# Latent attention with a soft mixture of experts: the order of the rotary fetches, their buffers, and one place in TensorE's order

## The chip, the cores and the metric

The kernel runs on one core of a Trainium2 chip. The metric is the device time of one execution in microseconds (us). Before the change it is 936.66 us, the median of three runs (935.01 to 938.88). TensorE multiplies matrices (PE in the profile), VectorE is DVE, ScalarE is ACT, GpSimd is POOL. SP issues nearly all transfers, in the order of the program; ACT issues a few small ones.

## What is computed

One transformer layer on 16 sequences of 256 tokens of width 128: attention with latent keys and values and rotary parts, then a soft mixture of 64 experts. The change touches the attention alone. Cut to what matters:

```python
kv_c = x @ W_kv                      # 32 wide, then RMS-normalised
q_c = x @ W_q                        # 64 wide
k_content, q_content = heads(kv_c @ W_kdec, 8), heads(q_c @ W_qdec, 8)
k_rope, q_rope = heads(x @ W_krope, 32), heads(q_c @ W_qrope, 32)
q_rope, k_rope = _apply_rope(q_rope, cos, sin), _apply_rope(k_rope, cos, sin)
q = concatenate([q_content, q_rope]); k = concatenate([k_content, k_rope])
attn = softmax(causal(einsum('bhqd,bhkd->bhqk', q, k) * scale))
out = einsum('bhqk,bhkd->bhqd', attn, v)          # 16 heads
```

## The kernel before

**Steps and slots.** The function `attention_and_dispatch` writes one program for each engine, and each is a loop over steps `k` from -3 to 17. In a full step (`k` from 0 to 14) the engines work on several sequences at once: step `k` takes the first scores of sequence `k`, the second scores and weighted sums of sequence `k - 1` (and the beginning of `k`), the rotary projections of `k + 1` and `k + 2`, and the output of `k - 2`. A step has eight slots, `s` from 0 to 7, and every engine goes through its list slot by slot. Nothing is scheduled by a planner: the order is the order in the code, an engine waits on semaphores, and what stands behind a waiting instruction on the same engine waits too.

**Scores are made twice.** `queries_by_keys` (L1177, L1181) makes the scores with the mask, of which DVE takes row maxima (`maxima`, L899). PE turns the maxima (`turn_maxima`, L1211), ACT copies them to `mT` (L632) and itself issues the 4 KB transfer that puts them into row 120 of the queries' stack `qs` (L635). `keys_by_queries` (L1165) then makes the transposed scores with the maxima already subtracted, ACT takes their exponential to `pt` (L616), POOL masks it (L494), and PE multiplies it with the values (`weigh`, L1195). Each sequence has two turns of maxima, for heads 0 to 7 and heads 8 to 15 (a half each): `keys_by_queries` waits for the first in slot 6 and for the second in slot 2 of the next step. The list `LATE` names the slots in which the next rotary projection (`next_chunk`, L1150) stands ahead of `keys_by_queries`; elsewhere it stands behind.

**Rotary parts go through memory.** A projection is multiplied with cosines and sines by DVE (`prod`, L916) and summed by POOL (`rot`, L503). ACT rounds the sum to 16 bits (`rotary_hi`, `rh`, L623), POOL takes the rest (`rest`, `rl`, L511). SP sends each to memory (`send_hi`, `send_lo`, L384, 128 KB each), and `fetch` brings both back in the layout of the stacks `ks` (keys) and `qs` (queries), with heads side by side (L404, 128 KB each). There are two sides (keys 0, queries 1) and two halves, so four pairs of sends in a step, and two fetches. A fetch is six rotary transfers, each behind a wait for the send it reads, and then six content transfers of 32 KB (L413). `rh` and `rl` have one buffer for each side, so `rotary_hi` and `rest` wait until the send of the half before has landed (`hi_out`, `lo_out`).

**SP's order in a step:** for the first half the sends, with the two content sends (L422) between them, then `fetch` of that half; then the sends of the second half and its `fetch`. **ACT's order over the border of a step:** exponentials of slot 7, values (L724), `rotary_hi` of the keys' first half, the second maxima (L632, L635), the copy `cf` of the content projection (L653), the normalised input (L641), exponentials of slot 0. PE's rotary projection of slot 0 waits for `cf`, since both use one bank.

Of the kernel before, what the change touches and what calls it, by code (L numbers as in the profile page):

```python
# [21 lines left out]
F16 = mybir.dt.float16  # L22
# [4 lines left out]
BATCH, T, D = 16, 256, 128  # L27
# [18 lines left out]
def wait(eng, sem, value):  # L46

    if isinstance(value, int) and value <= 0:
        return
    eng.wait_ge(sem, value)  # L50
# [61 lines left out]
def attention_and_dispatch(nc, outer, x, w_qkv, w_k, w_q, w_kcv, w_qc, g_kv, w_o, phi_t, phi_b,  # L112
# [3 lines left out]
    with ExitStack() as stack, ExitStack() as first:  # L116
        def sb(name, shape, dt=F32):
            return first.enter_context(nc.sbuf_tensor(name, shape, dt))
# [4 lines left out]
        def sem(name):  # L123
            return stack.enter_context(nc.semaphore(name))
# [37 lines left out]
        latents = sb("latents", [128, 4, T], F32R)  # L162
        lq, lkv = ([latents[:, 2 * n + i, :] for i in range(2)] for n in range(2))
        rot = [sb(f"rot{i}", [128, 2 * T]) for i in range(2)]
        rh = [sb(f"rh{i}", [128, 2 * T], F16) for i in range(2)]
        rl = [sb(f"rl{i}", [128, 2 * T], F16) for i in range(2)]

        cf = sb("cf", [128, 2 * T])
        ch, cl = sb("ch", [128, 2 * T], F16), sb("cl", [128, 2 * T], F16)
# [1 line left out]
        qs = [sb(f"qs{i}", [128, HEADS, T], F16) for i in range(2)]  # L171
        ks = [sb(f"ks{i}", [128, HEADS, T], F16) for i in range(2)]
# [78 lines left out]
        proj_done, proj_read = sem("proj_done"), sem("proj_read")  # L251
        content_hi, content_lo, content_out = sem("content_hi"), sem("content_lo"), sem("content_out")
        rope_sum, rope_hi, rope_lo = sem("rope_sum"), sem("rope_hi"), sem("rope_lo")
        hi_out, lo_out = [sem("hi_out0"), sem("hi_out1")], [sem("lo_out0"), sem("lo_out1")]
        stack_in = [[sem(f"stack_in{half}{i}") for i in range(2)] for half in range(2)]
        rows_done, max_read, mx_ready = sem("rows_done"), sem("max_read"), sem("mx_ready")
        mT_ps, mT_ready, m_in = sem("mT_ps"), sem("mT_ready"), sem("m_in")
# [74 lines left out]
            return (-1, s + 2) if s < 6 else (0, s - 6)  # L332


        LATE = (2, 6)


        def unit_heads(u):
# [9 lines left out]
        def phi_chunk(k, s):  # L348
            return PHI_AT.index((k, s)) if (k, s) in PHI_AT else None
# [3 lines left out]
        with nc.Block() as block:  # L353
            @block.sync
            def _(sp):
# [19 lines left out]
                def step(k, par, has):  # L375
                    nxt = 1 - par

                    def rope_at(p, side, part):
                        return rope_d[p, side, part].rearrange("p n -> (p n)").rearrange(
                            "(e r g n) -> e r g n", e=2, r=ROPE, g=GROUPS)  # L380


                    def send(p, half, side, buf, part, sent):
                        sp.dma_start(rope_at(p, side, part)[half].rearrange("r g n -> g r n"),  # L384
                                     buf[:, :]).then_inc(sent, 16)

                    def send_hi(b, p, half, side):
                        wait(sp, rope_hi, 4 * b + 2 * half + side + 1)
                        send(p, half, side, rh[side], 0, hi_out[side])

                    def send_lo(b, p, half, side):
                        wait(sp, rope_lo, 4 * b + 2 * half + side + 1)
                        send(p, half, side, rl[side], 1, lo_out[side])

                    def fetch(b, p, half):
                        heads = slice(8 * half, 8 * half + 8)
                        arrived = stack_in[half][p]
                        for side, dst, rows in ((0, ks[p], ((0, 64), (32,))),
                                                (1, qs[p], ((0, 32), (64,)))):
                            for part, out_done in ((0, hi_out), (1, lo_out)):  # L400
                                wait(sp, out_done[side], 16 * (2 * b + half + 1))
                                src = rope_at(p, side, part)[half]
                                for r in rows[part]:
                                    sp.dma_start(dst[r:r + 32, heads, :].rearrange(  # L404
                                                     "p h t -> p (h t)"),
                                                 src.rearrange("r g n -> r (g n)")
                                                 ).then_inc(arrived, 16)
                        wait(sp, content_out, 32 * (b + 1))
                        for side, dst, parts in ((0, ks[p], (0, 1, 0)), (1, qs[p], (0, 0, 1))):
                            for i, part in enumerate(parts):  # L410
                                src = content_d[p, part].rearrange("p n -> (p n)").rearrange(
                                        "(s e d n) -> s e d n", s=2, e=2, d=HD)[1 - side, half]
                                sp.dma_start(dst[96 + 8 * i:104 + 8 * i, heads, :].rearrange(  # L413
                                                 "p h t -> p (h t)"),
                                             src).then_inc(arrived, 16)

                    if has[1]:
                        send_lo(k + 1, nxt, 0, 0)
                        send_hi(k + 1, nxt, 0, 1)
                        wait(sp, content_lo, k + 2)  # L420
                        for part, buf in ((0, ch), (1, cl)):
                            sp.dma_start(content_d[nxt, part].rearrange("p n -> (p n)").rearrange(  # L422
                                             "(s p t) -> p s t", s=2, p=128),
                                         buf[:, :].rearrange("p (s t) -> p s t", s=2)
                                         ).then_inc(content_out, 16)
                        send_lo(k + 1, nxt, 0, 1)
                        if k == -1:
                            sp.wait_ge(filled, 2)
                            sp.wait_ge(filled_late, 2)
                        wait(sp, st_done, 8 * (k - 1) + 4)  # L430
                        fetch(k + 1, nxt, 0)
                        send_hi(k + 1, nxt, 1, 0)
                        send_lo(k + 1, nxt, 1, 0)
                    if has[1]:
                        send_hi(k + 1, nxt, 1, 1)
                        send_lo(k + 1, nxt, 1, 1)
                        wait(sp, st_done, 8 * k)
                        fetch(k + 1, nxt, 1)
                    if has[2]:
                        send_hi(k + 2, par, 0, 0)  # L440
                    if k == 0:
                        sp.wait_ge(weights_ready, 1)
                        sp.dma_start(raw[:, :], phi_t).then_inc(phi_in, 16)
                        sp.dma_start(bias[:, :], phi_b.unsqueeze(0)).then_inc(phi_in, 16)
                    if k == BATCH:
                        sp.wait_ge(phi_ps, 4)
                        sp.dma_start(raw[0:ROWS, HALF:], c_dshift).then_inc(shift_in, 16)
                steps(step)
                sp.wait_ge(xT2l_ready, BATCH)
                sp.dma_start(same[:, :], c_same).then_inc(c_in, 16)  # L450
# [9 lines left out]
            def _(pool):  # L460
# [20 lines left out]
                def step(k, par, has):  # L481
# [25 lines left out]
                    def rest(b, side, half):  # L507
                        turn = 4 * b + 2 * half + side
                        wait(pool, rope_hi, turn + 1)
                        wait(pool, lo_out[side], 16 * (2 * b + half))  # L510
                        pool.tensor_tensor(rl[side][:, :], rot[side][:, :], rh[side][:, :],  # L511
                                           ALU.subtract).then_inc(rope_lo, 1)

                    if k == -2:
# [50 lines left out]
            def _(act):  # L565
# [41 lines left out]
                def step(k, par, has):  # L607
# [11 lines left out]
                    def rotary_hi(b, side, half):  # L619
                        turn = 4 * b + 2 * half + side  # L620
                        wait(act, rope_sum, turn + 1)
                        wait(act, hi_out[side], 16 * (2 * b + half))
                        act.activation(rh[side][:, :], rot[side][:, :],  # L623
                                       ACT.Copy).then_inc(rope_hi, 1)


# [18 lines left out]
                    for s in range(8):  # L645
# [74 lines left out]
                        if s == 7 and has[1]:  # L720
                            wait(act, v_ps, k + 2)
                            wait(act, pv_done, 4 * k)
                            for c in range(2):
# [3 lines left out]
                                                         h=8)[:, :, c], ACT.Copy)  # L727
# [3 lines left out]
                        j = phi_chunk(k, s)  # L731
# [320 lines left out]
            def _(pe):  # L1052
# [70 lines left out]
                def step(k, par, has):  # L1123
# [96 lines left out]
                    def next_chunk(s):  # L1220
                        lead, m = AT_SLOT[s]
                        if has[lead]:
                            if (k, s) == (-2, 4):
                                pe.wait_ge(wk_ready, 1)
                            if (k, s) == (-2, 6):
                                pe.wait_ge(wq_ready, 1)
                            project(k + lead, (par + lead) % 2, m)

                    for s in range(8):
# [9 lines left out]
                        if s == 0 and has[1]:  # L1239
# [3 lines left out]
                            project(k + 1, 1 - par, CONTENT)  # L1243
                        if s not in LATE:
                            keys_by_queries(s)
# [15 lines left out]
                        if s != 0:  # L1261
                            next_chunk(s)
                        if s in LATE:
                            keys_by_queries(s)
# [440 lines left out]
```

## Time and profile before

| | |
|---|---|
| median of three runs | 936.66 us |
| the profiled execution | 941.09 us, its span 939.4 us, granted clock 0.983 |
| busy in the span | PE 853.4 (91%), DVE 744.0 (79%), ACT 439.3 (47%), POOL 415.5 (44%) |
| full attention steps, `k` = 0 to 14 | 39.76 to 405.09 us of the span |
| busy in these 365.33 us | PE 317.10, DVE 259.53, POOL 255.42, ACT 210.75 us |
| the 16 DMA engines there | 0.49 busy, 140 GB/s |
| after that | last steps of attention, experts, output: no fetch of the stacks |

The profile is one execution. Its page gives busy times and the costliest groups; the views asked of the trace are busy times of a stretch, who waited for whom, and instructions in order of time. A row of the last kind reads: start, duration, engine, line, operation, what it writes and reads, count of merged instructions, and in brackets the idle time of the engine just before and what ended it. SPq and ACTq are the queues on which SP and ACT issue transfers; their durations are those of issuing, not of the data's way.

### The profile page before, as it was taken

What the parts mean: (1) busy time and instruction counts of PE and PEld (TensorE: products, weight loads), DVE (VectorE), ACT (ScalarE), POOL (GpSimd) and SP (SyncE); (2) the same over time, 40 slices, a digit from 0 to 9 for tenths busy, and PEclk for the clock granted to TensorE, in tenths of its full rate; (3) what the DMA queues carried; (4) which work ended last, traced back from release to release, by engine and by line L of the source; (5) the groups of instructions that cost most, each with busy time, mean ns of one, the idle gap of its engine ahead of it and who ended that gap; (6) DMA issues with size and microseconds to landing.
All of it is one profiled execution on the core that took longest, in us unless ns stands there. A gap on an engine that the chain in (4) does not pass through costs nothing. (4 is left out here: it accounts for less than half of the span.)

```text
span 939.4 us, 17383 instructions
## 1 busy us (share of the span) xinstructions
PE 853.4 (91%) x6404; PEld 616.8 (66%) x6404; DVE 744.0 (79%) x1068; ACT 439.3 (47%) x891; POOL 415.5 (44%) x409
## 2 busy tenths in 40 slices
PE   3778889888888888888999999999999999999987
PEld 3666777777777777656566666666566766667753
DVE  6466777777777777555999999999967888988884
ACT  3434666656656566545333333333364444444420
POOL 4656777777777677623555544455510000000000
PEclk9779999999999999999999999999999999999999
DMA  6445444444444444430071000000000000000000
GB/s 164 125 128 170 137 139 142 140 137 141 139 142 139 137 137 138 139 101 1 1 197 32 1 1 1 0 1 1 1 1 1 1 12 12 12 11 1 12 11 23
DMA packets 50990, 66.46 MB, mean 71 GB/s; under 512 B 6745, under 2 KB 39865, under 8 KB 50777
## 3 DMA queue, kind: packets, MB, share of 16 engines
q1 hardware_dynamic: 50010, 65.08, 24.6%
q8 instruction: 52, 0.85, 0.4%
q10 hardware_dynamic: 896, 0.26, 0.2%
q14 instruction: 32, 0.26, 0.1%
HBM read 42.12 MB, written 23.07 MB: 69 GB/s over the span
## 5 line engine op out<-in xcount | busy, mean ns | idle before, releaser
L477 POOL TENSOR_TENSOR e<-e,rden_d 128x1024 f32<-128x1024 f32 x64 | 122.6, 1915 | 120.5 <-DVE rden_d L834 120.5
L616 ACT ACTIVATE pt<-score 128x768 f32<-128x768 f32 x128 | 103.4, 808 | 101.9 <-PE score L1165 91.0
L899 DVE TENSOR_REDUCE mx<-score 128x6 f16<-128x768 f32 x128 | 122.5, 957 | 22.3 <-PE score L1181 22.2
L916 DVE TENSOR_TENSOR prod<-sums,rope 128x512 f32<-128x512 f32 x128 | 87.8, 686 | 56.0 <-PE sums L1150 55.4
L1110 PE MATMUL sums<-e,xn 128*128 128x512 f32 x256 | 121.1, 594 | 1.1 <-DVE raw L870 0.8
L599 ACT ACTIVATE e<-score 128x1024 f32<-128x1024 f32 x64 | 65.5, 1023 | 100.2 <-PE score L1095 100.2
L511 POOL TENSOR_TENSOR rl<-rot,rh 128x512 f16<-128x512 f32 x64 | 74.2, 1159 | 75.1 <-DMA rope_d<-rl 72.6
L494 POOL TENSOR_SCALAR_AFFINE_SELECT pt<-pt 128x512 f32<-128x512 f32 x128 | 80.7, 636 | 45.5 <-ACT pt L616 45.4
L1165 PE MATMUL score<-qs,ks 128*128 128x128 f16 x768 | 65.5, 222 | 22.6 <-DMA qs<-mT 18.3
L839 DVE TENSOR_REDUCE md<-score 128x32 f32<-128x1024 f32 x64 | 78.2, 1222 | 6.0 <-PE score L1086 5.6
L503 POOL TENSOR_TENSOR rot<-prod 128x512 f32<-128x512 f32 x64 | 81.7, 1276 | 0.5 <-DVE prod L916 0.5
L1177 PE MATMUL score<-mask,identb 128*128 128x256 bf16 x256 | 72.2, 282 | 10.6 <-DMA qs<-content_d 6.1
L1181 PE MATMUL score<-ks,qs 120*128 120x128 f16 x768 | 80.5, 222 | 0.0
L854 DVE TENSOR_REDUCE den_d<-e 128x32 f32<-128x1024 f32 x64 | 77.0, 1202 | 0.5 <-ACT e L599 0.5
L848 DVE TENSOR_REDUCE mc<-score 128x32 f32<-128x1024 f32 x64 | 74.3, 1162 | 0.0
L1110 PEld LDWEIGHTS sums<-e,xn 128*128 128x128 f32 x256 | 47.6, 189 | 40.0 <-issue 32.1
L1181 PEld LDWEIGHTS score<-ks,qs 120*128 120x128 f16 x768 | 66.2, 99 | 3.9
L1165 PEld LDWEIGHTS score<-qs,ks 128*128 128x128 f16 x768 | 45.7, 98 | 32.2 <-issue 20.1
L623 ACT ACTIVATE rh<-rot 128x512 f16<-128x512 f32 x64 | 40.4, 632 | 52.8 <-DMA rope_d<-rh 42.5
L1483 ACT ACTIVATE ec<-lg_c 128x512 f32<-128x512 f32 x64 | 38.3, 598 | 48.3 <-PE lg_c L1580 48.3
L1150 PE MATMUL sums<-xTh,high 128*128 128x256 f32 x128 | 43.7, 341 | 17.5 <-ACT cf L653 15.2
L1195 PE MATMUL sums<-pt,vp 128*32 128x128 f32 x1536 | 55.3, 277 | 2.0 <-POOL pt L494 1.9
(228 smaller groups left out, 2061.0 us busy)
## 6 DMA issues: line engine op xcount, KB each, us to landing
ks<-rope_d SPq DMA_DIRECT2D x96, 128.0 KB
qs<-rope_d SPq DMA_DIRECT2D x96, 128.0 KB
rope_d<-rh SPq DMA_DIRECT2D x64, 128.0 KB
rope_d<-rl SPq DMA_DIRECT2D x64, 128.0 KB
ks<-content_d SPq DMA_DIRECT2D x96, 32.0 KB
qs<-content_d SPq DMA_DIRECT2D x96, 32.0 KB
content_d<-ch SPq DMA_DIRECT2D x16, 128.0 KB, 4.3
content_d<-cl SPq DMA_DIRECT2D x16, 128.0 KB, 6.0
```

What stands on the lines that cost most here:

```text
L477: pool.tensor_tensor(w, w, rden_d[:, u % 2, :].unsqueeze(2) .broadcast_to([128, HALF_E, SLOTS]), ALU.mult).then_inc(scaled, 1)
L494: pool.affine_select(out=diag, in_=diag, compare_op=ALU.is_ge, fill=0.0, base=0, pattern=[[0, 4], [1, 128]], channel_multiplier=-1).then_i ...
L503: pool.tensor_tensor(rot[side][:, :].rearrange("p (c t) -> p c t", c=2), prod[side][:, :, 0, :], prod[side][:, :, 1, :], ALU.add).then_inc ...
L616: act.activation(pt[:, (u // 2) % 2, at:at + 2, :], score[:, 0:2, 0:384], ACT.Exp, scale=SCALE).then_inc(exp_done, 1)
L839: dve.tensor_reduce(md[:, 0:HALF_E], lg.rearrange("p (n s) -> p n s", s=SLOTS), AX.X, ALU.max).then_inc(md_ready, 1)
L848: dve.tensor_reduce(mc[:, t, :] if rnd == 0 else mc2[:, :], lg.rearrange("p (n s) -> p s n", s=SLOTS), AX.X, ALU.max).then_inc(mc_read, 1)
L854: dve.tensor_reduce(den_d[:, :], e[:, (u - 1) % 4, :].rearrange("p (n s) -> p n s", s=SLOTS), AX.X, ALU.add).then_inc(den_sum, 1)
L899: dve.tensor_reduce(mx[:, half, :, at:at + 3:2].rearrange("p b e -> p e b"), score[:, 2:4, 0:384].rearrange("p e (b t) -> p e b t", b=3), ...
L916: dve.tensor_tensor(prod[side][:, c % 2], proj_of(9 * b + m).rearrange("p (a t) -> p a t", a=2), rope[:, :, :], ALU.mult).then_inc(proj_re ...
L1110: ins = pe.matmul(sums[:, 512 * j:512 * j + 512], xn2[:, v, 0:D], e[:, (u - 3) % 4, 512 * j:512 * j + 512], start=(v == 0), stop=(v == TIL ...
L1165: ins = pe.matmul(score[:, e, at:at + 128], ks[p][:, h, 128 * i:128 * i + 128], qs[p][:, h, 128 * j:128 * j + 128], start=True, stop=True)
L1181: ins = pe.matmul(bank[:, at:at + 128], qs[par][0:120, h, 128 * i:128 * i + 128], ks[par][0:120, h, 128 * j:128 * j + 128], start=False, s ...
```

## The change

Three edits. First, `fetch` issues the six content transfers ahead of its last rotary transfer, the queries' rests (`rotated(1, 1)`), and no longer behind it. Second, `rh` and `rl` get a buffer for each side and half, four of each in place of two, with a semaphore each; `rotary_hi` and `rest` now wait for the send of the same half of the sequence before. Third, `LATE` is `(6,)`: in slot 2 `keys_by_queries` stands ahead of the rotary projection.

```diff
-        rh = [sb(f"rh{i}", [128, 2 * T], F16) for i in range(2)]
-        rl = [sb(f"rl{i}", [128, 2 * T], F16) for i in range(2)]
+        rh = [[sb(f"rh{i}{j}", [128, 2 * T], F16) for j in range(2)] for i in range(2)]
+        rl = [[sb(f"rl{i}{j}", [128, 2 * T], F16) for j in range(2)] for i in range(2)]
...
-        LATE = (2, 6)
+        LATE = (6,)
...
-                            for part, out_done in ((0, hi_out), (1, lo_out)):
-                                wait(sp, out_done[side], 16 * (2 * b + half + 1))
...
+                        def rotated(side, part):
+                            out_done = (hi_out, lo_out)[part][side][half]
+                            wait(sp, out_done, 16 * (b + 1))
...
+                        rotated(0, 0)
+                        rotated(0, 1)
+                        rotated(1, 0)
                         wait(sp, content_out, 32 * (b + 1))
...
+                        rotated(1, 1)
...
-                        wait(pool, lo_out[side], 16 * (2 * b + half))
+                        wait(pool, lo_out[side][half], 16 * b)
...
-                        wait(act, hi_out[side], 16 * (2 * b + half))
-                        act.activation(rh[side][:, :], rot[side][:, :],
+                        wait(act, hi_out[side][half], 16 * b)
+                        act.activation(rh[side][half][:, :], rot[side][:, :],
```

SP's order in a fetch of the first half and the sends behind it, before. In brackets stand the semaphores an instruction waits for; `hi_out0` is the keys' side, `lo_out1` the queries' rests.

```order
L404 DMA ks1<-rope_d 32x2048 [waits hi_out0,st_done]
L404 DMA ks1<-rope_d 32x2048
L404 DMA ks1<-rope_d 32x2048 [waits lo_out0]
L404 DMA qs1<-rope_d 32x2048 [waits hi_out1]
L404 DMA qs1<-rope_d 32x2048
L404 DMA qs1<-rope_d 32x2048 [waits lo_out1]
L413 DMA ks1<-content_d 8x2048 [waits content_out]
L413 DMA ks1<-content_d 8x2048 x2
L413 DMA qs1<-content_d 8x2048 x3
L384 DMA rope_d<-rh0 4x32x512 [waits rope_hi]
L384 DMA rope_d<-rl0 4x32x512 [waits rope_lo]
```

The same place of SP's order after the change; the second digit of a buffer or semaphore is the half.

```order
L408 DMA ks1<-rope_d 32x2048 [waits hi_out00,st_done]
L408 DMA ks1<-rope_d 32x2048
L408 DMA ks1<-rope_d 32x2048 [waits lo_out00]
L408 DMA qs1<-rope_d 32x2048 [waits hi_out10]
L408 DMA qs1<-rope_d 32x2048
L420 DMA ks1<-content_d 8x2048 [waits content_out]
L420 DMA ks1<-content_d 8x2048 x2
L420 DMA qs1<-content_d 8x2048 x3
L408 DMA qs1<-rope_d 32x2048 [waits lo_out10]
L386 DMA rope_d<-rh01 4x32x512 [waits rope_hi]
L386 DMA rope_d<-rl01 4x32x512 [waits rope_lo]
```

The six content issues moved ahead of the one transfer that waits for the queries' rests; the sends of the next half still follow the fetch.

PE's order in slot 2 of a full step is the other place. Before:

```order
L1181 MATMUL score<-ks1,qs1 128x128 x3
L1150 MATMUL sums<-latents,high 128x256 [waits proj_read]
L1150 MATMUL sums<-latents,low 128x256
L1150 MATMUL sums<-latents,high 128x256
L1150 MATMUL sums<-latents,low 128x256
L1165 MATMUL score<-qs0,ks0 128x128 [waits m_in,exp_done]
L1165 MATMUL score<-qs0,ks0 128x128 x5
L1195 MATMUL sums<-pt,vp0 32x128 [waits masked]
```

The same slot after:

```order
L1189 MATMUL score<-ks1,qs1 128x128 x3
L1173 MATMUL score<-qs0,ks0 128x128 [waits m_in,exp_done]
L1173 MATMUL score<-qs0,ks0 128x128 x5
L1158 MATMUL sums<-latents,high 128x256 [waits proj_read]
L1158 MATMUL sums<-latents,low 128x256
L1158 MATMUL sums<-latents,high 128x256
L1158 MATMUL sums<-latents,low 128x256
L1203 MATMUL sums<-pt,vp0 32x128 [waits masked]
```

In 14 steps the six transposed score products, with their wait for the maxima's transfer (`m_in`), moved ahead of the four products of the projection.

## Rows read from the trace of the kernel before

**Rows 1.** 15 full steps: us; busy PE, PEld, DVE, ACT, POOL; clock; DMA share; GB/s.

```profile
39.76:405.09 365.33, 317.10 (x4051) 264.32 (x4052) 259.53 (x531) 210.75 (x484) 255.42 (x288) 0.98 0.49 140
```

**Rows 2.** Waits in the 15 full steps: engine, line, releaser: us, times, longest.

```profile
PE score L1165 <- DMA qs<-mT: 18.3, 14, 1.7
...
PE sums L1150 <- ACT cf L653: 14.5, 15, 1.6
...
PE score L1177 <- DMA qs<-content_d: 6.1, 7, 2.8
...
PE score L1165 <- ACT pt L616: 2.4, 4, 0.7
```

**Rows 3.** Instructions over the border of steps 6 and 7, in order of time.

```profile
210.91 0.28 PE L1211 MATMUL pre<-ident,mx 128*8 128x128 f16 x2
...
211.64 0.28 PE L1150 MATMUL sums<-latents,wkcv 128*128 128x256 f32 x1
...
212.27 0.63 ACT L623 ACTIVATE rh<-rot 128x512 f16<-128x512 f32 x1 [2.00 <-DMA rope_d<-rh]
...
212.81 0.36 ACT L632 ACTIVATE mT<-pre 8x256 f16<-8x256 f16 x1
...
212.99 0.44 PE L1217 MATMUL post<-ident,outn 128*128 128x128 f32 x2
213.19 0.63 ACTq L635 DMA_DIRECT2D qs<-mT  x1
...
214.23 0.60 ACT L653 ACTIVATE cf<-sums 128x512 f32<-128x512 f32 x1 [1.06 <-issue]
...
214.88 0.38 PE L1150 MATMUL sums<-xTh,high 128*128 128x256 f32 x1 [1.45 <-ACT cf L653]
```

**Rows 4.** ACT at the border of steps 14 and 15, with no `rh` there.

```profile
406.07 0.37 ACT L632 ACTIVATE mT<-pre 8x256 f16<-8x256 f16 x1 [0.27 <-PE pre L1211]
...
407.20 0.81 ACT L616 ACTIVATE pt<-score 128x768 f32<-128x768 f32 x1 [0.76 <-PE score L1165]
```

**Rows 5.** SP's queue through one step: issues in order of time.

```profile
208.29 0.51 SPq L384 DMA_DIRECT2D rope_d<-rh  x1
...
215.28 0.42 SPq L404 DMA_DIRECT2D qs<-rope_d  x1
...
216.99 0.30 SPq L404 DMA_DIRECT2D qs<-rope_d  x1
...
219.58 0.51 SPq L384 DMA_DIRECT2D rope_d<-rh  x1
...
227.23 0.42 SPq L404 DMA_DIRECT2D qs<-rope_d  x1
...
229.66 0.30 SPq L404 DMA_DIRECT2D qs<-rope_d  x1
...
232.06 0.51 SPq L384 DMA_DIRECT2D rope_d<-rh  x1
```

**Rows 6.** What SP waited for from an engine, 90.47 to 379.33 us.

```profile
SPq L404 <- PE score L1165: 6.6, 13, 0.9
```

**Rows 7.** The maxima's transfer in slots 4 to 6 of steps 6 and 15.

```profile
199.76 2.28 SPq L404 DMA_DIRECT2D ks<-rope_d  x2
...
200.41 0.63 ACTq L635 DMA_DIRECT2D qs<-mT  x1
...
206.79 0.49 PE L1165 MATMUL score<-qs,ks 128*128 128x128 f16 x6 [1.68 <-DMA qs<-mT]
...
418.36 0.63 ACTq L635 DMA_DIRECT2D qs<-mT  x1
...
421.92 0.50 PE L1165 MATMUL score<-qs,ks 128*128 128x128 f16 x6
```

**Rows 8.** PE in slot 2 of step 7.

```profile
218.60 0.36 PE L1150 MATMUL sums<-latents,high 128*128 128x256 f32 x1
...
219.17 0.51 PE L1165 MATMUL score<-qs,ks 128*128 128x128 f16 x6
```

More of the change, by code:

```diff
@@ L253, in attention_and_dispatch @@
         rope_sum, rope_hi, rope_lo = sem("rope_sum"), sem("rope_hi"), sem("rope_lo")
-        hi_out, lo_out = [sem("hi_out0"), sem("hi_out1")], [sem("lo_out0"), sem("lo_out1")]
+        hi_out, lo_out = ([[sem(f"{n}_out{i}{j}") for j in range(2)] for i in range(2)]
+                          for n in ("hi", "lo"))
         stack_in = [[sem(f"stack_in{half}{i}") for i in range(2)] for half in range(2)]
@@ L388, in send_hi @@
                         wait(sp, rope_hi, 4 * b + 2 * half + side + 1)
-                        send(p, half, side, rh[side], 0, hi_out[side])
+                        send(p, half, side, rh[side][half], 0, hi_out[side][half])
                     def send_lo(b, p, half, side):
                         wait(sp, rope_lo, 4 * b + 2 * half + side + 1)
-                        send(p, half, side, rl[side], 1, lo_out[side])
+                        send(p, half, side, rl[side][half], 1, lo_out[side][half])
                     def fetch(b, p, half):
@@ L397, in fetch @@
                         arrived = stack_in[half][p]
-                        for side, dst, rows in ((0, ks[p], ((0, 64), (32,))),
-                                                (1, qs[p], ((0, 32), (64,)))):
-                            for part, out_done in ((0, hi_out), (1, lo_out)):
-                                wait(sp, out_done[side], 16 * (2 * b + half + 1))
[L402 to L407, printed above, removed]
+                        def rotated(side, part):
+                            out_done = (hi_out, lo_out)[part][side][half]
+                            wait(sp, out_done, 16 * (b + 1))
+                            dst = (ks[p], qs[p])[side]
+                            src = rope_at(p, side, part)[half]
+                            for r in ((0, 64), (32,), (0, 32), (64,))[2 * side + part]:
+                                sp.dma_start(dst[r:r + 32, heads, :].rearrange(
+                                                 "p h t -> p (h t)"),
+                                             src.rearrange("r g n -> r (g n)")
+                                             ).then_inc(arrived, 16)
+                        rotated(0, 0)
+                        rotated(0, 1)
+                        rotated(1, 0)
                         wait(sp, content_out, 32 * (b + 1))
@@ L509, in rest @@
                         wait(pool, rope_hi, turn + 1)
-                        wait(pool, lo_out[side], 16 * (2 * b + half))
-                        pool.tensor_tensor(rl[side][:, :], rot[side][:, :], rh[side][:, :],
+                        wait(pool, lo_out[side][half], 16 * b)
+                        pool.tensor_tensor(rl[side][half][:, :], rot[side][:, :], rh[side][half][:, :],
                                            ALU.subtract).then_inc(rope_lo, 1)
```

## The prediction, made before the changed kernel was run

> **What bounds the kernel now.** I read the busy times of the stretch first, then who waited for whom, then the order of instructions at the places named there. The 15 full attention steps take 365.33 us, 24.36 a step, and PE is busy for 317.10 of them: 48.2 us are idle, 3.2 a step, while DVE, POOL and ACT have 106, 110 and 155 us free [rows 1]. So PE is the busiest engine, but something else keeps it waiting. Three waits hold most of its idle time: 18.3 us for the transfer of the maxima (`mT`), 14.5 us for ACT's copy `cf`, 6.1 us for a stack whose content had not arrived [rows 2], 38.9 us in sum. The rest, 9.3 us, is spread thinly.
>
> All three lead to one place, SP's queue. At a step's border ACT stands at `rh` until 212.27, idle for 2.00 us, because the send from the same buffer had not landed; `mT` and `cf` stand behind it in ACT's order, and PE idles 1.45 us for `cf` [rows 3]. The stacks come from SP. And the maxima's transfer is slow when a fetch is under way: with a fetch begun at 199.76 and the issue at 200.41, PE gets it at 206.79, 6.4 us after the issue; in step 15, with no fetch left, the same wait is over at most 3.6 us after the issue (418.36 to 421.92), and PE doesn't idle there [rows 7].
>
> SP's own queue runs in a cycle that waits for hardly any engine: from the `rh` send at 208.29 to the same send at 232.06 it takes 23.77 us [rows 5], about as long as a step, and over twelve steps only 6.6 us of its waits are for PE [rows 6]. What it waits for is landings. In the first fetch shown the queries' last rounded part is issued until 215.70 (215.28 and 0.42), and the rests follow at 216.99: 1.29 us of standing. In the second it is 227.65 to 229.66, 2.01 us [rows 5]. Behind each stand six content issues, 2.3 us (217.29 to 219.58) and 2.1 us (229.96 to 232.06), whose data are not what SP waits for there, and behind them the next sends. So the queue's cycle and PE's steps are geared together, and the queue is the slower partner.
>
> **The change part by part.**
>
> *Content ahead of the queries' rests.* The same twelve rotary and twelve content fetches are issued in a step; nothing is added. The content issues now fill the two stands: 1.29 us in one half (2.3 us of work cover it) and 2.01 in the other (2.1 cover it). The cycle becomes 23.77 - 1.29 - 2.01 = 20.5 us. That is not PE's time by itself, since SP computes nothing. It decides whether PE or the queue sets the step: without its three waits PE's step is (365.33 - 38.9) / 15 = 21.8 us, longer than 20.5. So I expect PE to become the bound, with 1.3 us a step to spare in the queue. The direct part is the 6.1 us of stack waits: content was the last to land, now the rests are, and they are issued at the same time as before with nothing behind them. Ends 0 and 6.1; I take 4.5, since most of it lies in the first three steps, where the queue still starts late.
>
> *Doubled buffers.* ACT's `rh` then waits for a send that landed a step ago, so the 2.00 us go. What is late next: PE's turn of the maxima ends at 211.19 (210.91 and 0.28), so `mT` can start then; where no `rh` stands ahead of it, in step 15, the next copy on ACT starts 1.13 us after `mT` (406.07 to 407.20) [rows 4]. That puts `cf` at 212.3 to 212.9, its projection being done at 211.92. PE reaches the instruction that needs it at 213.43 (212.99 and 0.44) [rows 3]. Half a microsecond of cover, so the whole wait goes: 14.5 us, nearest to its upper end; the lower end is 0, if another late engine stands in ACT's way. POOL's rests move forward in the same way and with them the sums behind them; POOL has 110 us free [rows 1], so I price that at nothing. If that cover is gone, the price is again part of the 14.5.
>
> *The maxima's wait, 18.3 us.* No edit touches it. It shrinks if fetch and maxima no longer meet. Today they always do, because one landing releases both the fetch and, by way of `rh`, the maxima. With the queue ahead of PE the fetch is over sooner, at the cost of some steps in which the two still meet while they slide past each other. Ends 0 and 18.3; I take 13, nearer to the row without a fetch [rows 7], with 5 us kept for some four steps of sliding at 1.3 us each.
>
> *Slot 2.* In 14 steps the second scores go ahead of a projection. The same work stays on PE. Before, they start at 219.17, and the projection ahead of them began at 218.60 [rows 8], so they now ask for the maxima 0.57 us earlier. Queued behind that wait are the projection, which DVE waits for, and the weighted sums. The maxima's issue is at 213.19 [rows 3], 5.4 us before 218.60; without ACT's stand it moves forward by more than one microsecond with PE's step. I take 0. Upper cost: if a transfer takes 6.4 us as in rows 7, 1.0 us in each of 14 steps, 14 us; the other way the exponential of slot 2 comes earlier, which PE gains at most as the 2.4 us of its waits for `pt` [rows 2].
>
> *New small waits.* With a step of 21.8 instead of 24.4 us the other engines' short waits grow. I take 2 us, an estimate of the size of the waits for `pt` in rows 2.
>
> Sum: 14.5 + 4.5 + 13 - 2 = 30 us. The profiled execution took 941.09 us (span 939.4), 4.4 above the median; by its time the result is 911. Against the median of 936.66 it is 906.7, so I say 907. Nothing behind the full steps changes.
>
> **The rivals.**
>
> *The maxima's wait stays.* In the Trainium skill, "DMA: Bandwidth & Descriptors", section "Queues, rings and completion order", an engine takes packets in turn from the queues that have work; by that rule 4 KB on ACT's queue would not stand behind SP's backlog, the wait would come from elsewhere, and sliding the fetch would save none of the 18.3 us. The same section lets a semaphore's increment land only after all earlier writes of that engine, across queues, which speaks the other way. As a mechanism of this kernel: the fetch is not what delays the maxima, or the two meet for good at a new place. Then 14.5 + 4.5 remain: 936.7 - 19 = 918. For it: some fetch is always on its way half of the time. Against it: 6.4 us with a fetch and under 3.6 without [rows 7]. A queue that gains only half of its 3.3 us, with a cycle of 22.1 and a step of the same length or a little more, gives about 912 to 918, so I count it here.
>
> *The transfers themselves set the pace.* If the rests land later by as much as content goes ahead of the next sends, the cycle stays at 23.8 us, and what PE no longer waits for at `cf` it waits for at the stacks. Then only the stack wait of the first step, 2.8 us (the longest of its row in [rows 2]), goes: 934. The section "Issuing engines are not separate DMA queues" of the same page says that all queues share the 16 engines, so order alone would gain nothing on full ones. Against it: the engines are 0.49 busy [rows 1], and the rests' send stands in the queue ahead of the content.
>
> *Slower: slot 2 becomes a stand.* If the gearing stays as it is (no slide, ACT no earlier) and the second maxima take the 6.4 us of rows 7, PE stands 1.0 us in slot 2 of 14 steps with the projection and the sums behind it: 936.7 + 14 - 2.8 = 948. It decides from the point where the maxima come later than 5.4 us after their issue while the other waits are not paid back. Against it: ACT's stand, the very thing that makes the maxima late at this border, is taken away by the second edit.
>
> **How the numbers follow.** Forecast (PE bounds, 898 to 912): 0.58. Maxima's wait stays or half a gain (912 to 922): 0.23. Transfers set the pace (about 934): 0.09. Slower (about 948): 0.04. Left over, between 922 and 932: 0.06. The range 898 to 922 holds 0.81; its lower end is all three waits gone (936.7 - 38.9), its upper end is the `cf` wait alone (936.7 - 14.5). A measurement of this kernel can tell about 0.5%, 4.7 us, from no change. Faster by more than that: 0.58 + 0.23 + 0.06 = 0.87; within it 0.09; slower 0.04.
>
> **What would show it.** In the changed kernel's waits the row of PE for `cf` is gone, and ACT has none for `rope_d<-rh`. SP's wait for the rests is nearly gone, and SP waits for POOL and PE instead, the sign that the queue runs ahead. PE's share of the full steps rises from 0.87 to 0.95 or more, at some 22 us a step. The maxima's wait is found in a few early steps only. I am wrong if PE's waits for `cf` come back as waits for the stacks at the beginning of slots 0 and 4 (then the transfers set the pace), if the wait for `mT` keeps its 18 us, or if it turns up in slot 2.

## The result, and the profile of the changed kernel

The changed kernel takes 908.16 us, the median of four runs (905.37 to 909.41), against 935.84 us for the kernel before in the same batch (933.57 to 938.88): a ratio of 0.970, with a 95% interval of 0.966 to 0.974. The forecast was 907 us, the range 898 to 922. The profiled execution took 907.59 us, its span 905.8 us, 33.6 less than the span before.

In the changed file lines have moved by 2 to 8: `mT` is L640 and its issue L643, `cf` L661, `rh` L631, `keys_by_queries` L1173, `queries_by_keys` L1185 and L1189, the projection L1158, the rotary fetch L408, the content fetch L420, the sends L386 and L430. First the busy time of stretches: step 2, steps 3 to 13, and all 15 full steps. The columns are those of rows 1.

```profile
85.16:109.60 24.44, 23.53 (x283) 19.86 (x283) 17.11 (x34) 14.60 (x34) 15.34 (x19) 0.87 0.52 160
109.60:349.63 240.03, 229.46 (x3102) 196.37 (x3102) 211.91 (x414) 161.28 (x375) 192.89 (x220) 1.00 0.50 151
...
38.15:374.19 336.04, 313.34 (x4052) 264.73 (x4052) 278.04 (x532) 211.76 (x484) 256.91 (x289) 0.97 0.51 154
```

The 15 full steps take 336.04 us where they took 365.33 [rows 1]: 29.3 us less, of the 33.6 in the span. PE is busy for 313.34 of them, 0.93. Its idle time went from 48.2 to 22.7 us, 25.5 less; the other 3.8 us are a shorter busy time for as many matmuls. By the trace a single matmul lasts as long as before in every large group (`queries_by_keys` 218 ns in both); but matmuls in a row overlap (at 215.10 and 215.22 us in the kernel before, each 0.28 long), and a stand ends the overlap. So fewer stands shorten the busy time as well; this is argued from the rows. Steps 3 to 13 last 21.82 us each (240.03 / 11), with PE busy for 0.96.

PE's waits in the same stretch (engine, line, releaser: us, times, longest):

```profile
PE score L1173 <- DMA qs<-mT: 7.6, 12, 1.5
PE score L1185 <- DVE mx L907: 6.6, 23, 0.7
PE score L1185 <- DMA qs<-rope_d: 4.7, 3, 2.6
PE sums L1158 <- ACT cf L661: 1.0, 1, 1.0
```

Against [rows 2], the wait for `cf` fell from 14.5 to 1.0 us and that for the maxima's transfer from 18.3 to 7.6. The stacks still cost 4.7, after 6.1, and what comes last there is now a rotary part and no longer content. A wait for DVE's maxima is new in this place of the list.

SP's waits in the same stretch:

```profile
SPq L408 <- DMA rope_d<-rh: 25.4, 22, 2.9
SPq L50 <- DMA rope_d<-rh: 21.4, 15, 2.4
SPq L430 <- POOL cl L547: 15.5, 12, 2.0
SPq L408 <- DMA rope_d<-rl: 9.8, 21, 0.9
SPq L386 <- POOL rl L519: 9.2, 18, 1.1
SPq L386 <- ACT rh L631: 5.5, 10, 1.3
...
SPq L408 <- PE score L1173: 3.2, 7, 0.8
```

L50 is a wait that stands as an instruction of its own, ahead of a fetch. The longest of SP's waits before, over its 15 full steps, is no longer long:

```profile
SPq L404 <- DMA rope_d<-rl: 61.3, 45, 2.9
```

It was 61.3 us and is 9.8. Of these, by the stack that the issue fills, 52.0 and 1.6 stand ahead of the queries' rests, the issue that the content now precedes. SP waited for almost no engine before, over twelve steps 6.6 us for PE [rows 6]. Now it waits 33.4 us for POOL, ACT and PE (15.5, 9.2, 5.5 and 3.2): it comes to its sends before the data are there.

### The profile page after: what moved, and what is told of

The parts are those of the page before. It is cut to its first block and busy times, and to the rows that moved or that the text cites. A ratio compares the mean times of both kernels' runs of the same rounds, so it can differ in the third digit from the quotient of the medians.

```text
span 905.8 us, 17379 instructions
## 1 busy us (share of the span) xinstructions
PE 848.2 (94%) x6404; PEld 616.5 (68%) x6404; DVE 761.3 (84%) x1068; ACT 440.3 (49%) x891; POOL 416.0 (46%) x409
## 5 line engine op out<-in xcount | busy, mean ns | idle before, releaser
L907 DVE TENSOR_REDUCE mx<-score 128x6 f16<-128x768 f32 x128 | 122.5, 957 | 21.9 <-PE score L1189 21.8
L1185 PE MATMUL score<-mask,identb 128*128 128x256 bf16 x256 | 72.1, 282 | 14.4 <-DVE mx L907 8.3
L1189 PE MATMUL score<-ks,qs 120*128 120x128 f16 x768 | 80.3, 221 | 0.0
L1173 PE MATMUL score<-qs,ks 128*128 128x128 f16 x768 | 65.5, 222 | 9.5 <-DMA qs<-mT 7.6
L1189 PEld LDWEIGHTS score<-ks,qs 120*128 120x128 f16 x768 | 66.0, 99 | 3.9
L1173 PEld LDWEIGHTS score<-qs,ks 128*128 128x128 f16 x768 | 46.9, 99 | 16.5 <-issue 8.7
L1092 PE MATMUL score<-high,xT2h 128*128 128x512 f32 x128 | 55.7, 435 | 0.9 <-ACT pt L624 0.9
L1585 PE MATMUL lg_c<-mcT,shift_c 96*128 96x512 f32 x112 | 54.3, 485 | 1.7 <-PEq L355 1.7
```

Of the source, the lines that this page charges most:

```text
L907: dve.tensor_reduce(mx[:, half, :, at:at + 3:2].rearrange("p b e -> p e b"), score[:, 2:4, 0:384].rearrange("p e (b t) -> p e b t", b=3), ...
L1173: ins = pe.matmul(score[:, e, at:at + 128], ks[p][:, h, 128 * i:128 * i + 128], qs[p][:, h, 128 * j:128 * j + 128], start=True, stop=True)
L1189: ins = pe.matmul(bank[:, at:at + 128], qs[par][0:120, h, 128 * i:128 * i + 128], ks[par][0:120, h, 128 * j:128 * j + 128], start=False, s ...
L1585: pe.matmul(bank, shift[:, :], mcT[:, at], start=True, stop=False)
```

## Experiments

Each kernel has its own runs of the kernel before on the same chip: 937.73 us (e1 to e4), 938.12 (e5 to e8) and 936.92 (e9 and e10).

### The three edits apart

**The buffers alone (e1).** The kernel before with four buffers for `rh` and `rl`; order of `fetch` and `LATE` as before.

```diff
-        rh = [sb(f"rh{i}", [128, 2 * T], F16) for i in range(2)]
+        rh = [[sb(f"rh{i}{j}", [128, 2 * T], F16) for j in range(2)] for i in range(2)]
...
+                        rotated(0, 0)
+                        rotated(0, 1)
+                        rotated(1, 0)
+                        rotated(1, 1)
                         wait(sp, content_out, 32 * (b + 1))
```

> The doubled buffers alone; fetch and slot 2 as before. Gearing theory (SP's queue runs a cycle of 23.8 us and sets the step): PE's wait for cf goes (from 14.5 to under 2 us), but comes back as waits for the stacks at slots 0 and 4, and the time stays near 936, 928 to 936 us. Additive theory (each wait is worth itself): cf's 14.5 us are gained, about 921 us.

Measured: 939.68 us, ratio 1.001 (0.9985 to 1.003). No change clear of noise. PE's waits from 38.1 to 405 us (its full steps end at 402.71), and SP's longest one:

```profile
PE score L1185 <- DMA qs<-content_d: 34.3, 23, 3.9
PE score L1173 <- DMA qs<-mT: 9.5, 10, 1.5
...
PE sums L1158 <- ACT cf L661: 0.7, 1, 0.7
```

```profile
SPq L408 <- DMA rope_d<-rl: 57.5, 43, 3.0
```

The edit did what it says: `cf` went from 14.5 to 0.7 us and `mT` from 18.3 to 9.5, 22.6 in sum. But the wait for the stacks rose from 6.1 to 34.3, by 28.2 (27.0 in the full steps). PE comes to the stacks earlier and waits there for a queue that runs as slowly as before, with its 57.5 us at the rests. So the waits for `cf` and `mT` were never a cost of their own: they were the place where PE was held back to the pace of the queue.

**Content ahead alone (e2).** The kernel before with the new order in `fetch`, the buffers and `LATE` as before.

```diff
+                        rotated(0, 0)
+                        rotated(0, 1)
+                        rotated(1, 0)
                         wait(sp, content_out, 32 * (b + 1))
...
+                        rotated(1, 1)
```

> Content ahead of the queries' rests alone; single buffers and slot 2 as before. Gearing theory: the cycle falls to about 20.5 us, the sends land before the next half asks for their buffers, so ACT's wait at the step's border goes too and nearly the whole gain is here: 908 to 916 us. Additive theory: only the stack waits go, cf's 14.5 us stay, 930 us or more.

Measured: 909.03 us, ratio 0.970 (0.966 to 0.973). This is the whole gain. PE's waits, then ACT's for `rh` in the kernel before and in this one:

```profile
PE score L1169 <- DMA qs<-mT: 10.7, 13, 1.7
...
PE score L1181 <- DMA qs<-rope_d: 3.0, 2, 2.4
...
PE sums L1154 <- ACT cf L657: 1.9, 4, 0.7
```

```profile
ACT rh L623 <- DMA rope_d<-rh: 42.5, 25, 5.0
```

```profile
ACT rh L627 <- DMA rope_d<-rh: 10.7, 6, 3.9
```

`cf` is down to 1.9 us although `rh` still has one buffer a side. With the queue ahead the send from that buffer has mostly landed when ACT comes back to it, and the second buffer has little left to save.

**Slot 2 alone (e3), and all but slot 2 (e4).** The kernel before with the new list, and the changed kernel with the old one.

```diff
-        LATE = (2, 6)
+        LATE = (6,)
```

> The kernel before with the slot 2 edit alone. Expected: no difference, 936 us within 3, PE's waits for the maxima spread over two slots or not at all. Rival of the prediction (slot 2 becomes a stand of up to 1.0 us in 14 steps): up to 948 us, with a wait for mT in slot 2.

> The changed kernel with the slot 2 edit undone. If slot 2 is worth nothing, as priced: 908 us within 1.5. If the earlier scores of slot 2 carry a part of the gain: 911 us or more.

Measured: 936.49 us, ratio 0.999 (0.997 to 1.001), and 909.08 us, ratio 0.969 (0.966 to 0.971). The place of the projection in slot 2 is worth nothing with either queue. In e3 PE's two longest waits are those of the kernel before (18.0 us for `mT`, 15.6 for `cf`). This is the longest of the changed kernel with the old list, whose time is that of the changed kernel though this wait is twice as long (15.5 for 7.6):

```profile
PE score L1173 <- DMA qs<-mT: 15.5, 13, 1.9
```

### How much room the queue has

If the queue has 1.3 us a step to spare, as I had worked out, then issues added to it are hidden up to that point. Two kernels cut content transfers in two, with the same bytes: all of them (e5, 12 more issues a step, the diff), and those of the queries alone (e8, 6 more).

```diff
-        STACKED = 16 * 12
+        STACKED = 16 * 18
...
-                                sp.dma_start(dst[96 + 8 * i:104 + 8 * i, heads, :].rearrange(
-                                                 "p h t -> p (h t)"),
-                                             src).then_inc(arrived, 16)
+                                for j in range(2):
+                                    few = slice(8 * half + 4 * j, 8 * half + 4 * j + 4)
+                                    sp.dma_start(dst[96 + 8 * i:104 + 8 * i, few, :].rearrange(
+                                                     "p h t -> p (h t)"),
+                                                 src[:, 4 * T * j:4 * T * j + 4 * T]
+                                                 ).then_inc(arrived, 16)
```

> The changed kernel with each content transfer of a fetch cut in two: the same bytes in 12 issues and not 6, some 2 us more on SP's queue in each fetch, 4 a step. If the queue has only the 1.3 us a step to spare that the prediction gives it, its cycle becomes the step again, 23.5 to 24.5 us, with waits for the stacks at slots 0 and 4: 930 to 943 us. If PE's own work bounds by a wide margin: under 912 us.

> The same with the queries' content alone cut in two: 9 issues, about 2 us more on the queue in a step. With 1.3 us to spare the step grows by 0.5 to 1 us: 914 to 922 us. With 2 us or more to spare: under 911 us.

Measured: 963.2 us, ratio 1.028 (1.023 to 1.032), and 929.96 us, ratio 0.991 (0.987 to 0.994), both later than expected. Steps 3 to 13 with all of them cut, and PE's wait for the stacks from 38.1 to 405 us:

```profile
119.74:399.10 279.36, 236.75 (x3103) 201.81 (x3104) 213.22 (x416) 163.23 (x374) 194.80 (x221) 0.97 0.46 132
```

```profile
PE score L1188 <- DMA qs<-rope_d: 43.5, 23, 3.9
```

The same with the queries' alone, SP's waits for engines there, and the durations of the added issues (ns, shortest, median, longest):

```profile
111.89:370.52 258.63, 234.14 (x3102) 200.10 (x3103) 212.67 (x415) 162.59 (x376) 193.84 (x220) 0.98 0.50 142
```

```profile
SPq L408 <- PE score L1177: 3.0, 8, 1.0
SPq L386 <- POOL rl L523: 1.2, 3, 0.5
SPq L386 <- ACT rh L635: 0.4, 1, 0.4
```

```profile
L423 SPq DMA_DIRECT2D qs<-content_d x132: 287/295/520, 117.6 to 366.7; - x132
```

Six more issues of 0.295 us are 1.8 us a step, twelve are 3.5. The steps are 23.51 us (258.63 / 11) and 25.40 (279.36 / 11): 1.7 and 3.6 more than 21.82. Almost every added microsecond is in the step, and in e8 PE's waits for `mT` and the stacks grow from 12.3 to 34.0 us. Without the added issues the cycles would be 21.7 and 21.9 us, an estimate from the same numbers. So the changed kernel's queue, its landings included, runs at about the pace of PE's steps, and the room I had counted on is a tenth or two, if any. The cut transfers are also smaller ones; the runs don't separate their size from their number. SP's waits for engines are no measure of it: they fall from 27.9 to 4.6 us in these eleven steps, and yet the steps grow by the issues.

The Trainium skill ("DMA: Bandwidth & Descriptors", section "Issuing engines are not separate DMA queues") says that another issuing engine saves only the sequencer's time for the issue, "usually small relative to the DMA itself". In these two kernels that time is what PE waits for in the end, with the 16 DMA engines half busy (0.46 and 0.50).

### What holds up the first three steps

In the changed kernel steps 0 to 2 take 71.45 us, 6.0 more than three later ones. SP's queue there, and PE at the border of steps 1 and 2:

```profile
34.76 0.52 SPq L386 DMA_DIRECT2D rope_d<-rh  x1
...
56.11 0.51 SPq L386 DMA_DIRECT2D rope_d<-rh  x1
```

```profile
68.27 0.48 SPq L451 DMA_DIRECT2D raw<-in_phi_t  x1
...
72.89 3.94 SPq L408 DMA_DIRECT2D ks<-rope_d  x3
...
81.23 0.52 SPq L386 DMA_DIRECT2D rope_d<-rh  x1
```

```profile
85.16 0.37 PE L1185 MATMUL score<-mask,identb 128*128 128x256 bf16 x1 [2.63 <-DMA qs<-rope_d]
```

The queue's cycle is 21.35 us from 34.76 to 56.11, and 25.12 us from there to 81.23. In the second one the load of `phi` for the stage after attention (L451, 1 MB) is issued at 68.27, and the next three rotary issues take 3.94 us. The changed kernel was then run with that load in step 6 (e6).

```diff
-                    if k == 0:
+                    if k == 6:
                         sp.wait_ge(weights_ready, 1)
```

> The changed kernel with the 1 MB load of the experts' weights on SP's queue moved from step 0 to step 6. Theory: in the first steps, where the queue is behind, that load is what makes the 2.6 us wait for a stack at the start of step 2, and the lower clock that follows it: wait under 1 us there, clock 1.00 in step 2, 903 to 906 us. Rival: the queue is late there by its start alone; no difference, 908 us within 1.5.

Measured: 908.81 us, ratio 0.968 (0.964 to 0.972). No gain over the changed kernel. Steps 0 to 2 end after 66.19 us in place of 71.45, 5.3 less, and step 2 has no stand. But later steps grew. Steps 5 and 6, steps 7 and 8, and the three rotary issues behind the load:

```profile
148.74:195.85 47.11, 42.03 (x565) 35.78 (x565) 39.14 (x77) 29.19 (x69) 35.22 (x41) 1.00 0.51 145
195.85:242.50 46.65, 43.04 (x565) 36.89 (x565) 38.94 (x77) 29.79 (x70) 35.41 (x41) 0.96 0.56 166
```

```profile
206.93 4.57 SPq L408 DMA_DIRECT2D ks<-rope_d  x3
```

Steps 7 and 8, in which the load is issued (202.28), take 3.0 us more than two of 21.82. Steps 5 and 6, ahead of it, take 3.5 more, so the load can't be their reason. There PE waits 4.2 us for `mT`, and from 148 to 196 us SP waits for an engine once, 0.3 us for POOL. The queue sets the pace there by itself. From 242.5 to 352.07 us, behind PE's stand of 1.66 us at the load, it waits 7.0 us for engines again, and the five steps take 21.91 each. One reading is that a step of 21.8 needs a queue that is ahead, that a delay of PE is one way in which it gets there, and that in the changed kernel the early load does that, at a cost of some 5 us in the first steps. It is not shown: no kernel here delays PE and nothing else. And e4 speaks against a part of it. Its load stands as early as in the changed kernel, and yet in its steps 3 to 13 SP waits only 6.8 us for engines, and a step takes 22.39:

```profile
107.16:353.40 246.24, 229.50 (x3103) 196.55 (x3103) 212.65 (x414) 161.21 (x375) 193.34 (x220) 1.00 0.51 149
```

In sum it is no more time either: the 15 full steps take 336.04 us in the changed kernel, 335.33 in e2, 336.58 in e6 and 336.21 in e7 (339.70 in e4), however they are spread over early and late steps. Each profile is one execution, and those of one kernel differ by up to 10 us (e6: 902.72 to 912.56), so some us between two stretches can be chance.

**The load behind the last fetch (e9).** Where the queue has nothing left to fetch, the load should be free: at the end of step 14, its products in slots 3 to 6 of step 15.

```diff
-        PHI_AT = [(BATCH - 2, 5), (BATCH - 2, 7), (BATCH - 1, 1), (BATCH - 1, 3)]
+        PHI_AT = [(BATCH - 1, s) for s in (3, 4, 5, 6)]
...
-                    if k == 0:
+                    if k == BATCH - 2:
                         sp.wait_ge(weights_ready, 1)
```

> The changed kernel with the 1 MB load of the experts' weights issued at the end of step 14, behind the last fetch, and the four small products that use it in slots 3 to 6 of step 15. Theory (SP's queue and PE are balanced, so any load on the queue during the full steps costs its own time wherever it stands): the 4 to 6 us that it cost at step 2 or at steps 5 to 8 are saved, 902 to 905 us. Rival: it is only traded for a wait in step 15, 907 to 910 us.

Measured: 919.37 us, ratio 0.981 (0.977 to 0.984), slower than the changed kernel, which neither the theory nor the rival had. PE's first product of the load and the stretch that follows, then steps 3 to 13, and the wait for the maxima's transfer:

```profile
384.22 2.08 PE L1333 MATMUL sums<-raw,differ 128*128 128x512 f32 x2 [3.85 <-DMA e<-in_phi_b]
```

```profile
384.22:392.00 7.78, 7.78 (x45) 3.59 (x45) 1.62 (x3) 2.02 (x4) 0.18 (x1) 0.50 0.00 1
```

```profile
106.14:350.76 244.62, 229.42 (x3102) 196.39 (x3103) 212.84 (x414) 161.04 (x375) 193.02 (x220) 1.00 0.52 150
```

```profile
PE score L1173 <- DMA qs<-mT: 17.3, 16, 2.3
```

By stretches, against the changed kernel: steps 0 to 2 end after 67.99 us in place of 71.45 (-3.5), the part that was meant. Steps 3 to 13 take 4.6 more, with 17.0 of the 17.3 us of the `mT` wait in the full steps and 5.4 us of SP's waits for engines in these eleven, where the changed kernel has 27.9: here, as in e4, the queue doesn't get ahead. Step 14 takes 2.5 less and step 15 up to the first products of the experts' stage 12.1 more (35.21 for 23.16), since all the products now lie there, the first behind a stand of 3.85 us and at a granted clock of 0.50. The sum is 10.7, the difference of the spans (916.5 and 905.8). Up to the end of step 14 the run is 1.3 us ahead, so the whole loss lies in step 15: the expectation had left out when the load lands.

**A shorter queue on top (e10).** The same kernel, with the rounded sends of the second half issued by ACT right behind `rh`.

```diff
-                        send_hi(k + 1, nxt, 1, 0)
...
-                        send_hi(k + 1, nxt, 1, 1)
...
+                        if half:
+                            wait(act, rope_hi, turn + 1)
+                            act.dma_start(rope_d[b % 2, side, 0].rearrange("p n -> (p n)").rearrange(
+                                              "(e r g n) -> e r g n", e=2, r=ROPE, g=GROUPS
+                                              )[half].rearrange("r g n -> g r n"),
+                                          rh[side][half][:, :]).then_inc(hi_out[side][half], 16)
```

> The same, and the sends of the second half's rounded parts issued by ACT right behind the rounding: two issues, 1.1 us a step, off SP's queue and on ACT's order. If the queue is still what holds the early steps and the maxima's transfer: 1 to 4 us below the run without it. If PE alone bounds, or ACT's stands behind its own issues (0.76 us each) come back to PE: no gain or up to 5 us lost.

Measured: 916.76 us, ratio 0.978 (0.976 to 0.981), 2.6 us below the one before it by the medians, with ranges that overlap (913.37 to 924.39 and 916.67 to 918.32), so no gain is shown. SP's first three waits from 38.1 to 374 us, steps 3 to 13, and PE's wait for ACT:

```profile
SPq L386 <- POOL rl L517: 47.6, 28, 3.4
SPq L430 <- POOL cl L545: 28.8, 14, 2.4
SPq L386 <- ACT rh L629: 19.9, 14, 2.1
```

```profile
109.94:354.62 244.68, 230.64 (x3103) 196.17 (x3103) 209.59 (x414) 160.53 (x375) 193.18 (x220) 1.00 0.51 149
```

```profile
PE score L1177 <- ACT pt L622: 5.6, 15, 0.5
```

Now the queue has room: it waits 96.3 us for POOL and ACT in that stretch. The steps are no shorter, 22.24 us (244.68 / 11). PE then waits for the exponential once a step, 0.37 us each, on an engine that now issues two sends more; PE is busy for 0.94. So a queue with room did not bring the step below 21.8 us. What it would bring without the two sends on ACT, this run doesn't show.

### What comes next on PE

In e7, the changed kernel with the weighted sums, and no longer the projection alone, ahead of `keys_by_queries` in slot 6, the maxima have longer to arrive.

```diff
-                        if s in LATE:
+                        if s in LATE and not has[-1]:
...
+                        if s in LATE and has[-1]:
+                            keys_by_queries(s)
```

> The changed kernel with the weighted sums ahead of the second scores in slot 6 (0.8 us of work in front of the wait for the maxima). If the remaining 7.6 us of that wait are worth themselves: 901 to 903 us. If DVE's maxima are next in line in slot 7 (steps without the wait for mT have 0.3 to 0.7 us for DVE there, and the same length): the wait goes and the wait for DVE grows, 907 to 909 us.

Measured: 910.42 us, ratio 0.970 (0.967 to 0.973), the time of the changed kernel. PE's first two waits:

```profile
PE score L1185 <- DVE mx L907: 11.6, 40, 0.7
PE score L1173 <- DMA qs<-mT: 5.7, 10, 2.2
```

Both rows go from 38.1 to 405 us. In that stretch the `mT` wait fell from 7.6 us in the changed kernel to 5.7, and that for DVE's row maxima rose from 8.3 to 11.6: behind the transfer DVE is late by at least as much.

## Why the prediction came out right, and where its steps were wrong

**The mechanism was right.** A queue geared with PE, and content issued into its stands, is what the first rows said [rows 5, 6]; content alone gives the whole gain, SP's wait for the rests fell from 61.3 to 9.8 us, and steps 3 to 13 last 21.82 us where 21.8 was worked out for all. Over all 15 a step lasts 22.40 (336.04 / 15), which is what the forecast's 30 us come to (335.33 / 15 = 22.4). The rival in which the transfers set the pace and nothing is gained in the later steps falls: the engines are 0.51 busy at 154 GB/s in place of 0.49 at 140. The slower rival, slot 2 as a stand, falls too (e3). The half gain among the rivals was priced wrongly: 15 steps of 22.1 us are 33.8 us less than 365.33, and so 903 us and not 912 to 918, inside the forecast's own 898 to 912.

**The sum was right, its terms were not.** Forecast of the change: 30 us. In the full steps of the profiles: 29.3; by the medians 27.7 (935.84 to 908.16), since the profiled execution before (941.09) lay above the median. By the waits of the profile:

| term | predicted | after, by waits |
|---|---|---|
| `cf` | -14.5 | 14.5 to 1.0: -13.5 |
| `mT` | -13 | 18.3 to 7.6: -10.7 |
| stacks | -4.5 | 6.1 to 4.7: -1.4 |
| new small waits | +2 | DVE's maxima 2.5 to 6.6: +4.1; all others 7.7 to 2.0: -5.7 |

That the sum came out has luck in it. `cf`, `mT` and the stacks gave 6.4 us less than forecast; the small waits came to 3.6 less than feared, and 3.8 us of busy time went that no term had. The sizes of the first two are near, but to credit them to edits was the mistake. I put the 14.5 us on the doubled buffers and 4.5 on the order of the fetch. The buffers alone gave nothing (939.68 for 937.73), the order alone 28.7 us (909.03 for 937.73). The step that failed is "Half a microsecond of cover, so the whole wait goes: 14.5 us", which followed the wait to ACT and asked only what stands next on ACT. It didn't ask what PE would wait for when it was earlier, and the paragraph before had the answer: the queue was the slower partner. A wait in a geared loop vanishes only if the slower partner is made faster. In e1 the very thing that I had listed as a sign against me, `cf` coming back at the stacks, is seen.

**The queue's cycle was mis-sized.** "The cycle becomes 23.77 - 1.29 - 2.01 = 20.5 us" left 1.3 us a step. The first undisturbed cycle lasts 21.35, and the added issues show almost no room. To take both stands off whole was right: ahead of the queries' rests 1.6 of 52.0 us are left. What I left out is what stands in the queue instead. In that cycle SP stood 0.74 us for POOL's rests (36.44 to 37.18) and 0.63 for the content's landing (52.85 to 53.48), of which the kernel before has 0.4 us in 15 steps and none; the waits for the rounded parts stayed (25.4 us at L408 for `rope_d<-rh`, 24.3 before by the same view). With 20.5 the queue would have slid far ahead; with 21.4 it stays close by.

**The maxima's wait.** The forecast of 13 us assumed that fetch and maxima meet in a few early steps only. They go on meeting. The fetch, the issue of the maxima and the product that needs them, in step 7:

```profile
206.67 1.36 SPq L408 DMA_DIRECT2D ks<-rope_d  x3
```

```profile
209.53 0.66 ACTq L643 DMA_DIRECT2D qs<-mT  x1
```

```profile
214.77 0.49 PE L1173 MATMUL score<-qs,ks 128*128 128x128 f16 x6 [0.29 <-DMA qs<-mT]
```

5.2 us from issue to use, 6.4 in the kernel before [rows 7]; what shrank is mostly the part of it that PE sees. By the rule of turns that the Trainium skill has in "DMA: Bandwidth & Descriptors", section "Queues, rings and completion order", this transfer would take its turn and not stand behind all of SP's; 5.2 us with a fetch under way, against less than 3.6 without [rows 7], doesn't agree with that. What holds it up is not shown here. Nor is the wait by itself a price: 7.6, 10.7 and 15.5 us of it (the changed kernel, e2, e4) stand beside times of 908 to 909.

**Slot 2** cost nothing, as taken.

**The signs.** `cf` is gone but for one wait of 1.0 us; ACT waits for no `rope_d<-rh`; SP waits for POOL, ACT and PE, and hardly for the queries' rests. The maxima's wait is not found in a few early steps only. PE's share is 0.93 over the full steps and 0.96 in steps 3 to 13, against 0.95 promised. The missing part lies in the first three steps, of which I had followed only the first, and in the last one.

## What to carry to other kernels

Where an in-order queue and an engine run in one loop, add up a cycle of each before crediting a wait: removing a wait on the faster of the two moves it, and only what shortens the slower one is time. Here six issues whose data were already there went into the queue's stands, and this order alone gave the whole gain. Once queue and engine were about equal, twelve or six more issues cost their own time in full.

## What the runs showed that I had not expected

**A stand of 2.63 us cost more than itself.** Two stretches around PE's stand at the border of steps 1 and 2; the last three numbers of a row are granted clock, DMA share and GB/s.

```profile
82.00:86.00 4.00, 1.37 (x12) 1.03 (x12) 2.97 (x6) 1.06 (x4) 3.01 (x3) 0.83 0.29 90
86.00:90.00 4.00, 4.00 (x41) 2.85 (x40) 0.96 (x1) 2.52 (x6) 0.01 (x1) 0.50 0.63 190
```

And step 2 of the kernel before, without such a stand:

```profile
90.47:114.48 24.01, 21.20 (x283) 17.88 (x283) 17.18 (x37) 14.59 (x34) 17.59 (x21) 1.00 0.49 138
```

PE was busy for 1.37 of 4 us, and then had a granted clock of 0.50, the lower level of 1.2 GHz, for 4 us of work without a gap (0.82 in the 4 us behind that). Step 2 keeps PE busy for 23.53 us in the changed kernel, and for 21.20 in the one before, with as many matmuls (x283): 2.3 us more for the same work. The stand of 3.85 us in e9 shows the same: 7.78 us at 0.50 behind it.

**One issue is not one price.** The first three rotary issues of a fetch took 1.36 us in step 7, 3.94 behind the 1 MB load, and 4.57 in e6 behind the same load in step 6. Of the 3.94 us 0.6 are a wait for the keys' rests; the first issue by itself took 2.57 us, against 0.43 in step 7. So a load that is 0.48 us in SP's row was followed by issues that took some us longer; that the load is the reason is likely, and not shown. In e8, without a second load, the unchanged issues stretched too: SP's issues take 18.2 us a step in steps 3 to 13, after 14.9, and the added ones are only 1.8 of that.
